# Parting the query, key and value loads, moving table loads to another queue, and re-banking the last attention step of a two-layer transformer kernel

### Which function is being tuned?

```python
x = L0_attn_x
xn = _layernorm(x, axis=-1)
x = x + _L0_attn_ref(xn, ...) + _L0_ffn_ref(xn, ...)
xn = _layernorm(x, axis=-1)
x = x + _L1_attn_ref(xn, ...) + _L1_ffn_ref(xn, ...)

# attention, both layers (causal mask in the second only)
scores = jnp.einsum('bhqd,bhkd->bhqk', q, k) * scale
probs = jax.nn.softmax(scores, axis=-1)
ctx = jnp.einsum('bhqk,bhkd->bhqd', probs, v)

# the second layer's feed-forward weights, from 8 bit planes
idx = idx | bits << p                       # for each plane p
w = jnp.take_along_axis(lut, idx, axis=1)   # a 4-bit and an 8-bit table
```

### What does the change do?

The loads of a step are parted: queries and keys wait for the last transposed scores of the step whose stage they take, values (with a semaphore of their own, which the product with the values waits for) for the last product with the values. The table loads go from SyncE's queue to GpSimd's. In the first chunk the codes are unpacked one plane per query and key tile, and the second eight planes beside the value and feed-forward tiles, with the second code store last. In an attention's last step the transposed scores go through five banks (0, 1, 2, 6, 7) instead of three, and projection tiles and the following transposes have banks 4 and 5 instead of 4 to 7.

```diff
-LOADS = SIDES * (len(Q_ROWS) + len(K_ROWS)) + 1
+LOADS = SIDES * (len(Q_ROWS) + len(K_ROWS))
...
+LAST_RING = (0, 1, 2, 6, 7)
+
+
+def ring_use(l, i):
+
+    start = score_place(l, 4 * len(GROUPS[l]) * (STEPS - 1))
+    if i < start:
+        return i % B_RING, i - B_RING
+    k, n = i - start, len(LAST_RING)
+    if k < B_RING:
+        return i % B_RING, i - B_RING
+    if k < n:
+        return LAST_RING[k], None
+    return (i - k + k % n) % B_RING if k % n < B_RING else LAST_RING[k % n], i - n
...
-            return TT + t if first or l == 2 and i != 2 else 2 + t % 2 if l < 2 else t
-
-        turn_bank = lambda l, i, t: TT + t if l and i == 0 else t % 2 if l else TT + t % 2
+            if l < 2:
+                return TT + t % 2 if first else 2 + t % 2
+            return TT + i if i < 2 else t if i == 2 else TT + t
+
+        turn_bank = lambda l, i, t: t % 2 if l and i else TT + t % 2
...
@@ chunk_stores (SyncE)
-                    if l == 0 and i == 0 and ot == QKT // 2 - 1:
-                        code_store(0)
-                    if l == 0 and ot == QKT - 1 and i + 1 < KT:
-                        code_store(i + 1)
-                    slot_tables(l, i, ot)
-                if l == 0 and i == 0:
-                    for r in range(2):
-                        table_load(sp, r)
+                if l == 0 and i + 1 < KT:
+                    code_store(i + 1 if i else 0)
                 for t in range(TT):
                     sp.wait_ge(S["v_used"], START + TT * i + t + 1)
...
-                    slot_tables(l, i, QKT + t)
                 if last:
 
                     sp.wait_ge(s_ones, ONES[l][1])
                     load(l, 1, 1)
+                    value_load(l, 1, 1)
...
-                    slot_tables(l, i, QKT + TT + t)
+                if l == 0 and i == 0:
+                    code_store(1)
...
+
+            def value_load(l, it, st):
                 src = vp[l][bass.ds(it, 1)].rearrange("o (k p) w -> p (o k) w", p=P)
-                sp.dma_start(vst[l][st], src).then_inc(s, DMA)
+                sp.dma_start(vst[l][st], src).then_inc(A[l][f"vload{st}"], DMA)
...
@@ attention_loads (SyncE)
                     if it + NSTAGE < STEPS:
+                        sp.wait_ge(S["s_ready"], START + 4 * nb * (it + 1))
+                        load(l, it + NSTAGE, it % NSTAGE)
                         sp.wait_ge(S["pv_done"], START + nb * (it + 1))
-                        load(l, it + NSTAGE, it % NSTAGE)
+                        value_load(l, it + NSTAGE, it % NSTAGE)
...
@@ GpSimd
+            def slot_tables(i):
+
+                for g in range((i - 1) * SLOT_COUNT, i * SLOT_COUNT):
+                    for p in slot_picks(g):
+                        r, j = divmod(p, POS)
+                        if j == POS - 1 and r + 2 < KT * POS:
+                            table_load(pool, r + 2)
...
@@ front (GpSimd)
+                    if l == 0 and i == 0:
+                        for r in range(2):
+                            table_load(pool, r)
+                    elif l == 0:
+                        slot_tables(i)
...
@@ front, chunk (VectorE)
-                        if l == 0 and i == 0:
-                            for e in range(2):
-                                code_plane(2 * ot // QKT, 2 * ot % QKT + e, then)
-                        elif l == 0 and i + 1 < KT:
-                            code_plane(i + 1, ot, then)
+                        if l == 0 and i + 1 < KT:
+                            code_plane(i + 1 if i else 0, ot, then)
...
                         slot(QKT + t)
+                        if l == 0 and i == 0:
+                            code_plane(1, t, then)
...
                         slot(QKT + TT + t)
+                        if l == 0 and i == 0:
+                            code_plane(1, TT + t, then)
...
@@ project_tile (TensorE)
                 if l == 2:
-                    if i % 2:
-                        pe.wait_ge(S["x_ready"], START + project_place(2, i // 2, t) + 1)
-                elif not first:
+                    if i < 2 and t:
+                        pe.wait_ge(S["x_ready"], START + project_place(2, i, t - 1) + 1)
+                    elif i == 3:
+                        pe.wait_ge(S["x_ready"], START + NCH * TT)
+                elif first:
+                    if t >= 2:
+                        pe.wait_ge(S["x_ready"], START + project_place(l, i, t - 2) + 1)
+                else:
...
@@ weigh_values (TensorE)
+                    if g == 0:
+                        pe.wait_ge(S[f"vload{it % NSTAGE}"], START + DMA * (it // NSTAGE + 1))
```

More of the change, by code:

```diff
@@ L376, in program @@
         AN = ("a_ready a_used mm mt mrow mload s_ready e_done p_masked pv_done cx cx_out0 cx_out1 den0 den1 "
-              "rden0 rden1 rden_out0 rden_out1 load0 load1 load2")
+              "rden0 rden1 rden_out0 rden_out1 load0 load1 load2 vload0 vload1 vload2")
         A = [sems(f"a{l}", AN) for l in range(2)]
-        SOFT = ("in", *(f"{n}_in{i}" for n in ("x", "ctx") for i in range(CHUNKS)), "cx_out0", "cx_out1", "den0", "den1", "rden_out0", "rden_out1")
+        SOFT = ("in", "in0", "in1", *(f"{n}_in{i}" for n in ("x", "ctx") for i in range(CHUNKS)), "cx_out0", "cx_out1", "den0", "den1", "rden_out0", "rden_out1")
         counted = [s for group in (D, *F, *A) for n, s in group.items() if n not in SOFT]
         def mix_bank(l, i, t, first=False):
-            return TT + t if first or l == 2 and i != 2 else 2 + t % 2 if l < 2 else t
-        turn_bank = lambda l, i, t: TT + t if l and i == 0 else t % 2 if l else TT + t % 2
+            if l < 2:
+                return TT + t % 2 if first else 2 + t % 2
+            return TT + i if i < 2 else t if i == 2 else TT + t
+        turn_bank = lambda l, i, t: t % 2 if l and i else TT + t % 2
         project_place = lambda l, i, t: 2 * t + i if l == 2 and i < 2 else TT * i + t
@@ L455, in code_store @@
                     sp.dma_start(dst, codeb[32 * j:32 * (j + 1)]).then_inc(D["code_out"], DMA)
[L457 to L463, removed]
             def chunk_stores(l, i, b, c, last=False):
@@ L525, in front_stores @@
                 load(l, 0, 0)
+                value_load(l, 0, 0)
                 for c in range(NCH):
@@ L543, in attention_loads @@
                 load(l, 2, 2)
+                value_load(l, 2, 2)
                 for it in range(STEPS - 1):
@@ L849, in exponential @@
                     o = prs[n % P_RING][:, SIDES * j + side, off:]
-                    act.activation(o, banks[score_place(l, 4 * n + k) % B_RING][:, off:], ACT.Exp, scale=SCALE)\
+                    act.activation(o, banks[ring_use(l, score_place(l, 4 * n + k))[0]][:, off:], ACT.Exp, scale=SCALE)\
                        .then_inc(S["e_done"], 1)
@@ L887, in one_hot @@
             def one_hot(r):
-                dve.wait_ge(D["in"][r % 2], START + 3 * DMA * (r // 2 + 1))
+                dve.wait_ge(D["in"][r % 2], 3 * DMA * (r // 2 + 1))
                 if r == 0:
@@ L1153, in negate @@
                         dve.wait_ge(S["mload"], START + MLOADS * DMA * it)
-                    rows = banks[row_place(l, it) % B_RING][0:QUAD * QT, 0:P]
+                    rows = banks[ring_use(l, row_place(l, it))[0]][0:QUAD * QT, 0:P]
                     dve.tensor_scalar(mrow[:, 0], rows, -1.0, None, ALU.mult).then_inc(step, 1)
@@ L1263, in pick @@
                 if j == 0:
-                    pe.wait_ge(D["in"][r % 2], START + 3 * DMA * (r // 2 + 1))
+                    pe.wait_ge(D["in"][r % 2], 3 * DMA * (r // 2 + 1))
                     pe.wait_ge(D["oh"], START + r + 1)
@@ L1324, in turn_rows @@
                     pe.wait_ge(S["xn"], START + n + 1)
-                    if i or l == 0:
-                        pe.wait_ge(S["xnt"], START + (n - 1 if t >= 2 else TT * i))
+                    pe.wait_ge(S["xnt"], START + (n - 1 if t >= 2 else TT * i))
                     for k in range(KT):
@@ L1497, in ring_free @@
                 def ring_free(i):
-                    if i >= B_RING:
-                        rows = [it for it in range(STEPS) if row_place(l, it) <= i - B_RING]
-                        if rows and row_place(l, rows[-1]) == i - B_RING:
+                    b = ring_use(l, i)[1]
+                    if b is None:
+                        pe.wait_ge(S["a_used"], START + first + per * (STEPS - 1))
+                    elif b >= 0:
+                        rows = [it for it in range(STEPS) if row_place(l, it) <= b]
+                        if rows and row_place(l, rows[-1]) == b:
                             pe.wait_ge(S["mrow"], START + len(rows))
                         else:
-                            pe.wait_ge(S["e_done"], START + i - B_RING + 1 - len(rows))
+                            pe.wait_ge(S["e_done"], START + b + 1 - len(rows))
                 def maxima_rows(it):
@@ L1510, in maxima_rows @@
                     ring_free(i)
```

(4 more changed lines are left out.)

### What did one profiled run look like?

The page is one execution under the profiler, slowest core; times in us unless marked ns, Lnnn a source line. Parts: engine busy times, 40 slices in busy tenths (PEclk is TensorE's granted clock), DMA queues, the critical chain, the costliest instruction groups (busy, mean ns, idle before and its releaser), DMA issues.

```text
span 2205.6 us, 27530 instructions
## 1 busy us (share of the span) xinstructions
PE 2036.8 (92%) x10480; PEld 845.1 (38%) x10480; DVE 1321.7 (60%) x1709; ACT 994.4 (45%) x2041; POOL 413.7 (19%) x672
## 2 busy tenths in 40 slices
PE   4599979999999999999999999899999999989995
PEld 3243424333333333333333444343354444444432
DVE  3545363658999999999961322224366776776611
ACT  1000010105878878788785110111056666665730
POOL 2010100001111111121121210100023343343520
PEclk9899989998999999999998999999978999988998
DMA  5435753543343353244321424422444554464314
GB/s 185 131 107 160 148 152 105 134 108 85 66 66 48 50 82 48 46 90 79 68 67 38 150 96 129 100 100 84 93 67 65 90 75 73 77 112 88 84 61 156
DMA packets 152691, 207.55 MB, mean 94 GB/s; under 512 B 23536, under 2 KB 96240, under 8 KB 150512
## 3 DMA queue, kind: packets, MB, share of 16 engines
q1 hardware_dynamic: 125504, 162.21, 33.5%
q0 software_dynamic: 23552, 38.32, 6.9%
q10 hardware_dynamic: 3504, 5.27, 0.6%
HBM read 131.25 MB, written 73.40 MB: 93 GB/s over the span
## 4 chain that ended last, share of the span: by engine, by line
PE 76%; DMA 11%; DVE 5%; SPq 4%; issue 2%; ACT 2%; POOL 0%; ACTq 0%; DVEq 0%; POOLq 0%
PE pair L1225 22%; PE bank L1540 17%; PE pair L1484 15%; PE bank L1524 10%; PE bank L1225 8%; DMA arena<-v_ones 4%; SPq L512 3%; DMA wqkv<-v_ones 2%; DMA q_parts<-arena 2%; PE pair L1231 2%; PE pair L1367 1%; DMA v_ones<-arena 1%; PE bank L1240 1%; DVE arena L1075 1%; DVE arena L987 1%
## 5 line engine op out<-in xcount | busy, mean ns | idle before, releaser
L1142 DVE TENSOR_REDUCE mx<-pair 128x2 f32<-128x1024 f32 (+3 forms) x840 | 900.0, 1107 | 198.9 <-PE pair L1231 125.6
L850 ACT ACTIVATE arena<-bank 128x512 f32<-128x512 f32 (+3 forms) x1196 | 594.1, 564 | 246.9 <-PE bank L1524 244.0
L850 ACT ACTIVATE prx<-bank 128x512 f32<-128x512 f32 (+2 forms) x596 | 292.8, 547 | 134.0 <-PE bank L1524 133.4
L1524 PE MATMUL bank<-qst_first,kst_first 50*128 50x512 f32 (+3 forms) x672 | 257.9, 466 | 6.8 <-ACT arena L850 3.8
L1225 PE MATMUL pair<-arena,wqkv 128*128 128x512 f32 x512 | 251.6, 632 | 10.8 <-DVE arena L1075 8.8
L642 POOL DMA_DIRECT2D ctx<-cx x256 | 125.4, 496 | 585.9 <-ACT cx L733 585.2
L1540 PE MATMUL bank<-arena 128*32 128x512 f32 (+3 forms) x1632 | 217.2, 606 | 0.0
L1524 PE MATMUL bank<-qst_third,kst_third 50*128 50x512 f32 (+3 forms) x560 | 211.8, 453 | 2.7 <-ACT arena L850 2.1
L1524 PE MATMUL bank<-qst_second,kst_second 50*128 50x512 f32 (+3 forms) x560 | 210.4, 446 | 0.4 <-DMA qst_second<-mrow 0.3
L1484 PE MATMUL pair<-kst_second,qst_second 48*128 48x512 f32 (+3 forms) x560 | 194.5, 460 | 15.2 <-DMA wqkv<-v_ones 9.7
L808 ACT ACTIVATE arena<-pair,bqk 128x512 fp32r<-128x512 f32 x64 | 44.0, 688 | 353.7 <-PE pair L1225 306.3
(11 more groups left out here) (146 smaller groups left out, 2079.0 us busy)
## 6 DMA issues: line engine op xcount, KB each, us to landing
q_parts<-arena SPq DMA_DIRECT2D x32, 512.0 KB, 3.0
k_parts<-arena SPq DMA_DIRECT2D x32, 512.0 KB, 2.8
v_ones<-arena SPq DMA_DIRECT2D x32, 512.0 KB, 3.2
arena<-v_ones SPq DMA_DIRECT2D x22, 512.0 KB, 10.2
qst_first<-q_parts SPq DMA_DIRECT2D x72, 128.0 KB, 4.5
kst_first<-k_parts SPq DMA_DIRECT2D x72, 128.0 KB, 7.4
wo<-code_halves SPq DMA_DIRECT2D x8, 1024.0 KB
prx<-code_halves SPq DMA_DIRECT2D x8, 1024.0 KB
```

What stands on the lines that cost most here:

```text
L850: act.activation(o, banks[score_place(l, 4 * n + k) % B_RING][:, off:], ACT.Exp, scale=SCALE)\
L1142: dve.reduce_max(mx[:, it % 2, half, 2 * side:2 * side + 2, qt:qt + 1], pair[n % 2][:, :, 0:w], AX)\
L1524: pe.matmul(banks[i % B_RING][:, off:], kst[l][st][r:r + BROWS, j, kt * P:(kt + 1) * P], qst[l][st][r:r + BROWS, j, qh * CHUNK + off:(qh + ...
```

### What were the times without the change?

| | before |
|---|---|
| time, median of 3 | 2197.38 us |
| profiled execution, its time | 2207.29 us |
| its span | 2205.6 us |
| TensorE (PE) busy | 2036.8 us, 92% |
| VectorE (DVE) busy | 1321.7 us, 60% |
| ScalarE (ACT) busy | 994.4 us, 45% |
| GpSimd (POOL) busy | 413.7 us, 19% |
| chain that ended last | PE 76%, DMA 11%, DVE 5%, SyncE's queue 4% |

### What happened to the run time?

New time over old: 0.9655, so faster.

The changed kernel takes 2122.21 us (median of 4, 2119.51 to 2124.81) where the kernel before took 2197.14 us: a ratio of 0.9655, 95% interval 0.9637 to 0.9674, 75 us less.

A forecast was written before the change was run, and what follows sets the result against it. The prediction took TensorE to bound the second attention, with load waits and lost clock there and store waits in the first front. It summed 2197.4 - 60 - 20 - 1 = 2116 us and predicted 2118 us, range 2095 to 2160 us.

The forecast's parts named there:

- Loads, forecast 60 us: Second attention: nearly all 24.2 us of load waits go, some clock loss stays; 60 us of 74 us gained.
- 0.11 x 455 = 50 us: Second attention: clock of 0.89 over the stretch, with TensorE busy at low clock, counted as 50 us of lost time.
- About 5 us earlier: Second attention: query and key loads start two groups of about 2.4 us earlier; the longest wait was 3.4 us.
- The first front, forecast 20 us: First front: VectorE's 24.3 us wait for a value store behind the second code store and two table loads; 20 us gained.
- moved, not saved: First front: the code planes' work only changes place; no gain of its own was given.
- The ring of five banks, forecast 1 us: Where TensorE is busy 72.49 of 75 us: five banks help, two for projection tiles and transposes add waits; net 1 us gained.
- GpSimd's queue bringing tables late, the way to the other side: First front: 14 later tables come 7 us later each, TensorE feels 98 us, kernel about 2214 us; chance of slower 0.04.
- The opening premise: Whole kernel: two places lose time that the change acts on; elsewhere TensorE is busy and its clock stays up.

### Why was the prediction right, and where its terms were off?

The forecast was 2118 us in 2095 to 2160; measured were 2122.21 us. The sum came out well, its terms less so, and that the errors cancelled was luck.

**The main cause.** The change is faster because TensorE no longer waits, once in a step of the second attention, for the loads of a later step, and because VectorE and TensorE no longer stand in the first front's first chunk behind a value store. The load parting (queries and keys loaded earlier, values on their own semaphore) put in alone took 29 us off the time (16 to 43, ratio 0.9866), and the changed kernel without it took 22.8 us more. The first front's part alone (table loads on GpSimd's queue, code planes spread) took off 25 us (16 to 35, ratio 0.9884). With the five banks, which were not run alone, that makes the 61 us of the whole change in the comparison in which all of it was run (0.9719).

**Loads, forecast 60 us.** The mechanism was right: the waits of 24.2 us in total are gone, and the clock, which fell behind them from 1.00 to 0.50 with TensorE busy all the time, stays up. The Trainium skill describes such a case in "TensorE: Matmul & The Clock Gate", section "HAM oscillation — how this bites in real kernels": waits for DMA between bursts of matmuls send the clock down again and again, at a price of the slow time times (1 - 1.2/2.4). The trace before agrees in the fall, with TensorE busy 4.00 of 4.00 us at 0.50 behind a wait of 2.7 us; it does not fall behind every wait here. The size was off: this is the term that was mis-sized. In the profiled pair the middle of the second attention, the same matmuls in each kernel (some 3500), became 51 us shorter (436 to 385 us), but in timed runs the part is worth 23 to 29 us. The step that failed is taking the lost clock of one execution, 0.11 x 455 = 50 us, as what the waits cost in every one. That middle part ran at a clock of 0.90 (436 us, waits of 24.2 us) in the kernel before and at 0.96 (405 us, waits of 19.1 us) in the changed kernel without the parting. A wait of some 2 to 3 us can lower the clock, but does not each time. Two waits for loads (in brackets at the end of a row) and the 6 us behind each (us, busy of PE, PEld, DVE, ACT, POOL, clock, DMA share, GB/s), in the changed kernel without the parting:

```profile
1714.62 0.50 PE L1506 MATMUL pair<-kst_first,qst_first 48*128 48x512 f32 x1 [2.72 <-DMA arena<-v_ones]
1863.85 0.79 PE L1506 MATMUL pair<-kst_third,qst_third 48*128 48x512 f32 x1 [1.82 <-DMA arena<-v_ones]
...
1714.62:1720.62 6.00, 6.00 (x54) 2.73 (x55) 3.94 (x6) 3.72 (x8) 0.62 (x1) 1.00 0.01 1
1863.85:1869.85 6.00, 6.00 (x29) 2.57 (x29) 2.05 (x2) 2.17 (x4) 0.53 (x1) 0.50 0.00 0
```

Behind the wait of 2.72 us the clock was 1.00, behind the one of 1.82 us it was 0.50. The profiled execution of before, at 2207 us, was of the dearer kind: in later comparisons that kernel took from 2166 to 2202 us.

**"About 5 us earlier".** The forecast had the loads start two groups earlier, about 5 us. They start 3.4 us earlier, no more than the longest wait. That it sufficed had a second reason, which the forecast named without a price: the scores no longer wait for the values, issued last. Each of the two alone removed the waits (2152.52 us with the values' semaphore alone, 2157.84 us with the earlier start alone).

**The first front, forecast 20 us.** That the table loads delay the value stores was read rightly: with the table loads moved alone, VectorE's 24.3 us wait for the value store was gone. But the forecast priced the code planes at nothing ("moved, not saved") and missed that sixteen planes between the first chunk's eight query and key tiles held TensorE back. Before, TensorE was busy 20.3 of the 28 us from 60 to 88 us; with the planes spread alone it was busy 20.0 of the 20 us from 60 to 80 us. With the planes spread alone the first chunk was 9.1 us shorter. With the tables moved alone it was 12.5 us shorter, since the loads then met the key stores: ScalarE waited 14.2 us for one of these. With both it was 24 to 27 us shorter in four traces. By time the two alone are worth 22 and 15 us and both together 25 us, so whether they add up is not shown.

**The ring of five banks, forecast 1 us.** The last step of the first attention became 5.8 us shorter (48.7 to 42.9 us from the first projection tile to the next layer's transposes). The forecast looked at the second attention's last step, where TensorE was busy 72.49 of 75 us, and there the tiles come no closer. This part was not run alone. What the first two leave of the 61 us (61 - 29 - 25) is 7 us; the changed kernel without the parting against the first front's part alone, by their ratios (0.9823 and 0.9884), gives 13 us. Both come from subtraction and are uncertain by about their own size. Four traces with three banks at full clock show 48.6 to 48.7 us there, three traces with five banks 42.9 us; which wait the two added banks took away was not isolated.

**GpSimd's queue bringing tables late, the way to the other side.** It did not happen: the broadcast loads landed 5.9 to 6.5 us after issue (median; the first two of the front 7.7 and 17.6 us), and TensorE's wait for a one-hot table of VectorE was 3.8 us in all against 3.6 us before.

**Why the terms' errors did not show.** Loads 60 against 23 to 29 us, front 20 against 25, banks 1 against 7: forecast 81 in all, measured 61 in one comparison and 75 in the first. The first comparison's kernel before was slower, 2197 us against 2180 and 2183 us in the two later ones; its profiled execution had a mean clock of 0.940, below that of all 28 later runs (0.941 to 0.961). The changed kernel took 2122 and 2120 us. So a dear kernel before made up for much of the oversized term. The forecast was made from that execution, and in its own stage the part did bring 51 us; why the kernel before was slower in the first comparison is not known. The opening premise, that elsewhere TensorE's clock stays up, was not so either: before, it was 0.72 from 490 to 520 us and from 1580 to 1620 us, and 0.81 at the end. The change does not act there, so the sum did not suffer.

### What carries over to other kernels?

Put on one semaphore only what the waiting instruction reads; scores that waited for values which they do not read, issued last and needed later, made 24 us of waits, and parting the loads was worth 23 to 29 us. Look at which stores a large load meets: two table loads that nobody needed yet were issued just ahead of a value store that gave a buffer back, the store landed 20.5 us after its issue, and VectorE and TensorE both waited. Another queue alone did not free the stores: with the table loads on GpSimd's queue, key stores landed up to 13.8 us after issue, and ScalarE waited. Only with the code planes spread as well, when the loads met stores that were hardly waited for, was the first chunk 24 to 27 us shorter. Price a lost clock from several executions, not from one profile, since with waits of 19 and 24 us the lost clock was 16 us in one and 44 us in another.

### What did the runs show of the hardware?

The clock that the same kernel is granted differs from execution to execution, and the time moves with it. The kernel before ran in 2168.0 us at a mean clock of 0.959 and in 2191.1 us at 0.947: 0.012 x 2191 = 26 us of clock for 23 us of time. The changed kernel spread less, 2112.9 to 2128.4 us at 0.964 to 0.960, where the clock is 9 of the 15 us.

With the waits for loads gone the middle of the second attention ran at 0.97 to 1.00 in five traces, and with them left in at 0.90 to 0.98 in five others. In these five the clock was lower the longer the waits were in all: 0.98 with 12.7 us, 0.97 with 17.5, 0.96 with 19.1, 0.92 with 22.7 and 0.90 with 24.2 us. One trace each does not show how much of it is chance.

A store can land late though the large load beside it stands on another queue. In the changed kernel two value stores issued by SyncE at 72.6 and 73.2 us landed after 3.4 and 5.5 us; the next two, issued at 76.8 and 79.8 us, behind GpSimd's table loads of 74.2 and 75.9 us, landed after 19.1 and 17.6 us. The mean busy share of the DMA engines was 0.77 to 1.07 from 72 to 96 us.
